# Two small-head attentions rebuilt: scores in both orientations, transposed probabilities, and one stretch of value products per group of four heads

## The chip, the cores and the metric

The kernel runs on one core of a Trainium2 chip. The metric is the device time of one execution in microseconds (us), from three runs each. The engines are named as the profile names them: PE is TensorE (its matmuls), PEld its weight loads, DVE is VectorE, ACT is ScalarE, POOL is GpSimd and SP is SyncE, which here only issues DMAs (its rows are marked SPq).

## What is computed

A network of four layers over 2 sequences of 512 tokens, 256 features, each layer an attention-like block and a feed-forward block, each with a layer norm before it and its result added to x. Two of the attentions have 16 heads of 16 features: that of layer 0 (with a bias on its output) and that of layer 2 (keys and values through a latent of 64, and a factor of 1.5 on scores closer than 64 positions). Cut to what matters:

```python
q, k, v = (x @ W).reshape(b, s, 16, 16).transpose(0, 2, 1, 3)   # for Wq, Wk, Wv
scores = einsum('bhqd,bhkd->bhqk', q, k)
scores = where(causal, scores, -inf)         # layer 2: scores * 1.5 where |q - k| < 64
attn = softmax(scores * scale, axis=-1)
ctx = einsum('bhqk,bhkd->bqhd', attn, v).reshape(b, s, 256)
x = x + ctx @ Wo + bo                        # layer 2 has no bo
```

## The kernel before

The program is eight parts in order (layer 0 attention, layer 0 experts, layer 1 scan and MLP, layer 2 attention and experts, layer 3 attention and MLP). A barrier of all engines stands between two parts. Ahead of them `make_constants` lets POOL build masks and identities while x is loaded; it ends in a barrier too.

Both small-head attentions are one function, `attention`. It begins with the layer norm and a transpose of x (`Front`), and PE projects q and k in eight tiles of 128 features by 512 tokens (L332), then v (L338). Each q and k tile is split into three bf16 parts that add up to the float32 value (class `Split`: ACT rounds at L183 and L186, DVE takes the rest at L196 and L201), so that one bf16 matmul over 8 stacked products of parts, 128 rows in all, gives scores of float32 quality. For that stacking the parts go to DRAM (`store_parts`, L290) and come back per head in the stacked order (`load_head`, L300): six DMAs per head, for q and for k two of 48 rows and one of 32 rows, each row 1024 bf16 (2 KB). The source of a DMA is three (or two) blocks of 16 rows; the target is 48 (or 32) partitions. There are two buffers, one per head of a pair.

The main loop has 8 turns of two heads; a head has 8 units, one per query tile of 128 in either sequence. Per unit:

- PE makes the scores of 128 queries by n keys (n is 128 to 512, L353) and adds the causal mask with a matmul of the identity (L356).
- DVE takes the row maximum from PSUM (L476); in layer 2 it first multiplies the near scores by 1.5 (L472).
- ACT takes the exponential of the score less the maximum, with the row sum (L426).
- PE transposes the float32 probabilities (L363); ACT copies them as f16 (L436) and DVE makes the f16 remainder (L482).
- PE multiplies both f16 halves with v (L373). After 8 units DVE adds the parts and divides by the row sums (L489 to L494).

SP loads the next head into a buffer once its scores of the turn before are all made (L315). After the loop PE transposes the context (L398) and multiplies with the output weights (L405), and DVE adds to x (L515).

SP issues its DMAs in the order of the program. At the start of layer 0 that is: x, then the 31 weight loads of `early_loads` (of all layers, the two weights of the last MLP, `l3_fc` and `l3_proj`, among them), two stores of 3 MB that fill the buffers of the expert rows with blanks (L535), and only then the stores and loads of the attention. Layer 3's attention begins with sums over `l3_fc` and `l3_proj` (class `Ternary`: ACT at L2025 and L2028, PE at L2034), which stand ahead of PE's first transposes.

## Time and profile before

| | us |
|---|---|
| median of three runs | 1717.94 (1709.68 to 1720.74) |
| the profiled execution | 1705.83 |
| its span, first to last instruction | 1704.1 |
| layer 0: first score matmul to first output transpose | 66.71 to 229.88 |
| layer 2: first score matmul to first output transpose | 705.38 to 888.36 |

How to read it: the span is what the rows' times are counted in, from its first instruction. A row of the timeline has a start, a duration, an engine, a line, what is written and read, a count, and in brackets the idle time of the engine before it with what ended it. In the windows view PEclk is the granted share of TensorE's full clock (0.50 is 1.2 GHz, 1.00 is 2.4 GHz), "DMA share" is the mean busy share of 16 DMA engines and GB/s what they moved.

### The profile page before, as it was taken

How to read it: one execution, taken by the hardware profiler on the slowest of the kernel's cores; microseconds unless marked ns; L12 is line 12 of the kernel's file. 1: busy time of each engine (PE TensorE's matmuls, PEld its weight loads, DVE VectorE, ACT ScalarE, POOL GpSimd, SP SyncE). 2: the span in 40 equal slices, each digit the busy share in tenths (PEclk: the TensorE clock that was granted, in tenths of full speed). 3: DMA queues.
4: the chain of work that ended last, by engine and by line, in shares of the span. 5: the costliest groups of instructions: out<-in, count | busy, mean ns of one | idle time of the engine just before them, and what ended most of it. 6: DMA issues, size and time to landing. Idle time of an engine off the chain costs nothing. (4 is left out here: it accounts for less than half of the span.)

```text
span 1704.1 us, 24979 instructions
## 1 busy us (share of the span) xinstructions
PE 1262.8 (74%) x7926; PEld 975.4 (57%) x7926; DVE 912.1 (54%) x2108; ACT 773.6 (45%) x1792; POOL 370.3 (22%) x725
## 2 busy tenths in 40 slices
PE   6366762773978595666666997888389999999967
PEld 3244441552445483344445886777367878888756
DVE  6377752444657645789976446666333332332234
ACT  4367731662432241666653336676243333333323
POOL 2000003552015400000001404555113434333110
PEclk9689985886889697878887999999789999999988
DMA  9411103562000000211102605876400000000000
GB/s 294 164 54 53 56 3 110 164 190 75 1 1 0 1 1 1 107 50 46 46 24 93 202 32 208 303 279 226 173 13 1 1 1 1 0 0 1 1 1 25
DMA packets 73542, 127.86 MB, mean 75 GB/s; under 512 B 12512, under 2 KB 51248, under 8 KB 69744
## 3 DMA queue, kind: packets, MB, share of 16 engines
q1 hardware_dynamic: 69712, 116.39, 20.3%
q0 software_dynamic: 3744, 10.39, 1.6%
q8 instruction: 45, 0.74, 0.2%
q14 instruction: 41, 0.34, 0.1%
HBM read 102.77 MB, written 23.99 MB: 74 GB/s over the span
## 5 line engine op out<-in xcount | busy, mean ns | idle before, releaser
L363 PE MATMUL psum<-ident,layer_attention_work 128*128 128x128 f32 x640 | 142.1, 327 | 89.9 <-DVE layer_attention_work L482 82.8
L363 PEld LDWEIGHTS psum<-ident,layer_attention_work 128*128 128x128 f32 x640 | 78.7, 158 | 153.4 <-ACT layer_attention_work L426 74.6
L476 DVE TENSOR_REDUCE layer_attention_work<-psum 128x1 f32<-128x128 f32 (+3 forms) x256 | 125.2, 489 | 60.5 <-PE psum L356 55.2
L436 ACT ACTIVATE layer_attention_work<-psum 128x128 f16<-128x128 f32 (+3 forms) x256 | 111.8, 437 | 91.7 <-PE psum L373 90.3
L426 ACT ACTIVATE layer_attention_work<-psum,layer_attention_work 128x128 f32<-128x128 f32 (+3 forms) x256 | 134.2, 524 | 38.2 <-DVE layer_attention_work L476 37.8
L2342 ACT ACTIVATE layer_attention_probs<-psum 128x512 f32<-128x512 f32 x128 | 76.4, 597 | 159.4 <-PE psum L2282 156.8
L2293 PEld LDWEIGHTS psum<-layer_attention_kv,layer_attention_probs 128*128 128x128 f32 x1024 | 133.2, 191 | 16.1 <-issue 5.2
L2293 PE MATMUL psum<-layer_attention_kv,layer_attention_probs 128*128 128x129 f32 x1024 | 135.7, 276 | 1.9 <-DVE layer_attention_o_tok L2399 1.6
L2282 PE MATMUL psum<-layer_attention_qT,layer_attention_kT 128*128 128x512 f32 x384 | 129.9, 446 | 1.4 <-DVE layer_attention_kT L2385 1.4
L938 PE MATMUL psum<-layer_experts_gu_parts,layer_experts_row_parts 128*128 128x512 f32 (+2 forms) x552 | 126.6, 375 | 1.0 <-DVE layer_experts_gu_parts L748 1.0
L482 DVE TENSOR_TENSOR layer_attention_work<-psum,layer_attention_work 128x128 f16<-128x128 f32 (+3 forms) x256 | 123.6, 483 | 5.5 <-ACT layer_attention_work L436 3.5
L353 PE MATMUL psum<-layer_attention_big 128*128 128x128 bf16 (+3 forms) x256 | 84.7, 332 | 55.8 <-DMA layer_attention_big<-qk_parts 55.7
L963 PE MATMUL psum<-layer_experts_down_parts,yer_experts_hidden_parts 128*128 128x256 f32 (+1 forms) x483 | 78.8, 309 | 59.0 <-DVE yer_experts_hidden_parts L1213 59.0
L815 POOL COPY layer_experts_rows<-token_number 128x8 f32<-128x8 f32 x2 | 0.4, 198 | 557.9 <-POOLq L2796 557.9
L761 POOL TENSOR_TENSOR layer_experts_down_parts<-arena,layer_experts_down_parts 128x1280 fp32r<-128x1280 f32 x25 | 74.2, 2968 | 164.8 <-ACT layer_experts_down_parts L755 98.8
L963 PEld LDWEIGHTS psum<-layer_experts_down_parts,yer_experts_hidden_parts 128*128 128x128 f32 (+1 forms) x483 | 65.5, 200 | 74.4 <-DVE yer_experts_hidden_parts L1213 71.0
L938 PEld LDWEIGHTS psum<-layer_experts_gu_parts,layer_experts_row_parts 128*128 128x128 f32 x552 | 95.9, 201 | 11.7 <-DVE layer_experts_gu_parts L748 1.2
L748 DVE TENSOR_TENSOR layer_experts_gu_parts<-arena,layer_experts_gu_parts 128x1280 fp32r<-128x1280 f32 x50 | 77.1, 1580 | 15.7 <-ACT layer_experts_gu_parts L744 15.7
L373 PEld LDWEIGHTS psum<-layer_attention_qkv,layer_attention_work 128*128 128x128 f16 x1280 | 79.8, 106 | 7.9 <-DVE layer_attention_work L482 2.1
L373 PE MATMUL psum<-layer_attention_qkv,layer_attention_work 128*128 (+1 forms) x1280 | 79.4, 191 | 1.6 <-DVE layer_attention_work L482 1.6
L2282 PEld LDWEIGHTS psum<-layer_attention_qT,layer_attention_kT 128*128 128x128 f32 x384 | 66.0, 191 | 19.3 <-issue 10.5
L1195 DVE TENSOR_TENSOR layer_experts_row_parts<-psum,layer_experts_row_parts 128x256 fp32r<-128x256 f32 x46 | 19.5, 425 | 101.4 <-ACT layer_experts_row_parts L1034 101.4
(343 smaller groups left out, 2752.4 us busy)
## 6 DMA issues: line engine op xcount, KB each, us to landing
arena<-in_l_gu SPq DMA_DIRECT2D x25, 1280.0 KB, 7.2
arena<-in_l_down SPq DMA_DIRECT2D x25, 640.0 KB
layer_attention_big<-qk_parts SPq DMA_DIRECT2D x128, 96.0 KB
layer_experts_ring<-in_l_gu SPq DMA_DIRECT2D x23, 352.0 KB, 3.3
qk_parts<-layer_attention_big SPq DMA_DIRECT2D x8, 768.0 KB, 8.4
grouped_rows<-layer_attention_blank SPq DMA_DIRECT2D x2, 3059.0 KB, 22.6
layer_experts_work<-grouped_rows SPq DMA_DIRECT2D x46, 128.0 KB, 4.0
layer_attention_big<-qk_parts SPq DMA_DIRECT2D x64, 64.0 KB
```

Source lines behind the costliest of these rows:

```text
L353: pe.matmul(S_BANKS[k % 4][:, 0:n], stacked[:, slot, 0, q0:q0 + P], stacked[:, slot, 1, b * SEQ:b * SEQ + n], start=True, stop=False)
L363: last = pe.transpose(T_BANKS[k % 2][:, m * P:(m + 1) * P], probs[:, k % 2, m * P:(m + 1) * P], c.ident)
L373: last = pe.matmul(C_BANKS[k // QTOK][:, at:at + PARTS3 * HD], p[:, k % 2, m * P:(m + 1) * P], v_parts[:, b * SEQT + m, bass.ds(h, 1), :, ...
L426: act.activation(probs[:, k % 2, 0:n], S_BANKS[k % 4][:, 0:n], ACT.Exp, bias=negmax[:, k % 4:k % 4 + 1], accum_out=rowsum[:, k // QTOK, b ...
L436: act.activation(hi[:, k % 2, 0:n], T_BANKS[k % 2][:, 0:n], ACT.Copy)\
L476: dve.tensor_reduce(negmax[:, at], S, AX.X, ALU.max, negate=True)\
L482: dve.tensor_tensor(lo[:, k % 2, 0:n], T_BANKS[k % 2][:, 0:n], hi[:, k % 2, 0:n], ALU.subtract).then_inc(s["lo_ready"], 1)
L748: dve.tensor_tensor(gu_part(i, 1, kk), raw_gu_piece(i, kk), as_f32(gu_part(i, 0, kk)), ALU.subtract).then_inc(gu_split, 1)
L938: last = pe.matmul(gu_out(b, lo, hi), row_parts[:, b % 2, a, kk, :], gu_part(SH + b, w_, kk)[:, lo:hi], start=(n == 0), stop=(n == len(ste ...
L963: last = pe.matmul(Y_BANK[:, 0:D], turned[0:size, a, n, :], down_part(SH + b, w_, n), start=(n == 0 and j == 0), stop=(n == NCH - 1 and j ...
L2282: last = pe.matmul(bank[3 + v % 2][:, :], kT[:, b, x, m * P:(m + 1) * P], qT[:, b, y, j, :], start=(p == 0), stop=(p == len(PASSES) - 1))
L2293: last = pe.matmul(O[i // 2][:, i % 2, :], probs[:, v % 4, i * P:(i + 1) * P], kv[:, b, m, L3D:2 * L3D + 1], start=(m == 0 and i % 2 == 0) ...
```

## The change

It rewrites `attention`. The work is now 8 groups per attention, a group being four heads of one sequence. In step s of the new loop PE does three things on three groups: row-wise scores of group s (only for the maxima), column-wise ("turned") scores of group s-1, and the value products of group s-2.

- Scores are made twice, queries by keys as before and keys by queries. DVE takes maxima of the first (L551; in layer 2 one `tensor_tensor_reduce` multiplies and reduces, L547). The maxima of a group are split in two bf16 halves, transposed by PE (L397), copied by ACT, and subtracted from the turned scores by PE with 40 matmuls of 128 columns against a selector `pick` (L388). In layer 2 DVE multiplies the near turned scores too (`widen`). ACT then takes the exponential of 512 columns at a time, straight into the float32 operand of the value products: no transposes of probabilities, no f16 halves, no row sums on ACT.
- The value products (L408) are float32: v of one head, padded to 32 columns with a column of ones that gives the row sum, is the stationary operand; four heads write four column tiles of 32 (`tile_position`); the 16 products of a group stand in one stretch. ACT copies the result, PE turns it back (four transposes), DVE divides.
- v is no longer split. The stacked operands come per group: 24 DMAs, for every head, and for q and k, two of 48 rows and one of 32 rows, each row 512 bf16 (1 KB); one semaphore per group, three buffers in a ring.
- Only 7 of the 31 early loads stay ahead of the attention's stores. The blanks (now four DMAs: zeros, and ten words per row) and the other loads follow the last group's loads (`later_loads`). `l3_fc` and `l3_proj` move into shared memory and are loaded at the start of layer 3's attention, ahead of its own weights.
- POOL makes three more constants (`causalT`, `bandT`, `pick`) before the first barrier.

Core of the diff:

```diff
+            def load_group(g):
+                b, hg = GROUPS[g]
+                if g >= STACK_RING:
+                    sp.wait_ge(s["st_main"], SPG * (g - STACK_RING + 1))
+                for a in range(2):
+                    for i in range(PARTS3):
+                        n = min(PARTS3, 8 - PARTS3 * i)
+                        rows = c.parts_dram[a][:, hg*HEADS4*HD:(hg+1)*HEADS4*HD, b*SEQ:(b+1)*SEQ]
+                        src = rows[0:n] if a == 0 else rows[i:i + 1].to_broadcast([n, HEADS4*HD, SEQ])
+                        for j in range(HEADS4):
+                            sp.dma_start(stacked[at:at + n * HD, g % STACK_RING, j, a, :],
+                                         src[:, j * HD:(j + 1) * HD, :])
...
+                for j in range(HEADS4):
+                    last = pe.matmul(C_BANK[j * VW:(j + 1) * VW, m * P:SEQ],
+                                     v32[:, b * SEQT + m, hg * HEADS4 + j, :],
+                                     pt[:, g % 2, j, PT_AT[m]:PT_AT[m] + n], start=(m == 0),
+                                     tile_position=(0, j * VW))
...
+            for step in range(NG + 2):
+                for j in range(HEADS4):
+                    if 1 <= step <= NG:
+                        turned_scores(step - 1, j)
+                    if step < NG:
+                        scores(step, j)
+                    if step >= 2 and j == 2:
+                        for m in range(SEQT):
+                            values(step - 2, m)
+                    if 1 <= step <= NG:
+                        if j == 0:
+                            turn_maximum(step - 1)
+                            pe.wait_ge(s["m_copied"], step)
+                        less_maximum(step - 1, j)
+                    if j == 1 and step >= 3:
+                        turn_context(step - 3)
...
+            pool.memset(c.pick[:, :, :], 0.0).then_inc(made, 1)
...
+            sp.dma_start(c.l3_fc, c.dram["l3_fc"]).then_inc(c.l3_mlp_loaded, 16)
+            sp.dma_start(c.l3_proj, c.dram["l3_proj"]).then_inc(c.l3_mlp_loaded, 16)
             sp.dma_start(wk, c.dram["l3_wk"]).then_inc(s["wkv_loaded"], 16)
```

SP before, from the end of the early loads in layer 0 (`qk_parts` is the DRAM buffer of the parts, `layer_attention_big` holds parts and stacked operands):

```order
L2692 DMA l_proj<-in_l_proj 128x1280
L535 DMA grouped_rows<-layer_attention_blank 128x23x266 x2
L290 DMA qk_parts<-layer_attention_big 128x3x1024 x2
L300 DMA layer_attention_big<-qk_parts 48x1x1024 x2
L300 DMA layer_attention_big<-qk_parts 32x1x1024
L300 DMA layer_attention_big<-qk_parts 48x1x1024 x2
L300 DMA layer_attention_big<-qk_parts 32x1x1024
```

SP now, from the end of its seven early loads:

```order
L626 DMA l_router<-in_l_router 128x16
L276 DMA qk_parts<-layer_attention_big 128x3x1024 x2
L291 DMA layer_attention_big<-qk_parts 48x1x512 x8
L291 DMA layer_attention_big<-qk_parts 32x1x512 x4
L291 DMA layer_attention_big<-qk_parts 48x1x512 x8
L291 DMA layer_attention_big<-qk_parts 32x1x512 x4
```

The first store has moved ahead of the blanks and of 24 loads; a group's 24 loads are half as long in a row and four times as many as a head's six.

PE before, one unit after the other in the loop of layer 0, from the first unit of a head on (waits in brackets are the semaphores that the instruction waits for):

```order
L353 MATMUL psum<-layer_attention_big 128x128 [waits l0a_probs_ready,l0a_head_loaded1]
L356 MATMUL psum<-causal,identb 128x128
L363 MATMUL psum<-ident,layer_attention_work 128x128 [waits l0a_probs_ready,l0a_lo_ready]
L363 MATMUL psum<-ident,layer_attention_work 128x128 x3
L373 MATMUL psum<-layer_attention_qkv,layer_attention_work 128x48 [waits l0a_lo_ready]
L373 MATMUL psum<-layer_attention_qkv,layer_attention_work 128x48
```

PE now, in the first head of step 2 of layer 0 (L370 and L373 are turned scores, L353 and L355 row-wise scores, L397 turns the maxima, L388 subtracts them):

```order
L370 MATMUL psum<-layer_attention_big 128x128
L373 MATMUL psum<-causalT,identb 128x128
L353 MATMUL psum<-layer_attention_big 128x512 [waits l0a_max_done,l0a_stack_loaded2]
L355 MATMUL psum<-causal,identb 128x128
L353 MATMUL psum<-layer_attention_big 128x128 [waits l0a_max_done]
L355 MATMUL psum<-causal,identb 128x128
L353 MATMUL psum<-layer_attention_big 128x384
L355 MATMUL psum<-causal,identb 128x128
L397 MATMUL psum<-identb,layer_attention_work 128x128 [waits l0a_m_split]
L388 MATMUL psum<-layer_attention_work,pick 128x128 [waits l0a_m_copied]
L388 MATMUL psum<-layer_attention_work,pick 128x128 x7
```

Behind the wait for a group's loads there stands, in PE's order, the subtraction for the group before it, and later in the same step the value products of the group before that.

## Rows read from the trace of the kernel before

**Rows 1.** Timeline of SP: stores (L290) and loads (L300) of parts.

```profile
35.97 10.41 SPq L290 DMA_DIRECT2D qk_parts<-layer_attention_big  x2
55.46 8.96 SPq L300 DMA_DIRECT2D layer_attention_big<-qk_parts  x12
...
78.80 131.48 SPq L300 DMA_DIRECT2D layer_attention_big<-qk_parts  x84
...
694.39 9.03 SPq L300 DMA_DIRECT2D layer_attention_big<-qk_parts  x12
```

**Rows 2.** Timeline of PE: first scores of layers 0 and 2, first output transposes.

```profile
66.71 0.27 PE L353 MATMUL psum<-layer_attention_big 128*128 128x128 bf16 x1 [26.78 <-DMA layer_attention_big<-qk_parts]
...
229.88 0.69 PE L398 MATMUL psum<-ident,layer_attention_work 128*128 128x128 f32 x2 [1.04 <-DVE layer_attention_work L494]
...
705.38 0.27 PE L353 MATMUL psum<-layer_attention_big 128*128 128x128 bf16 x1 [9.38 <-DMA layer_attention_big<-qk_parts]
...
888.36 0.69 PE L398 MATMUL psum<-ident,layer_attention_work 128*128 128x128 f32 x2 [1.04 <-DVE layer_attention_work L494]
```

**Rows 3.** Windows: engines' busy us, PEclk, DMA share, GB/s.

```profile
0.80:6.00 5.20, 0.00 (x0) 0.00 (x0) 0.00 (x0) 1.28 (x1) 4.60 (x12) 1.00 0.68 209
...
55.00:64.00 9.00, 0.00 (x0) 0.00 (x0) 0.00 (x0) 0.00 (x0) 0.00 (x0) 0.50 0.14 51
64.00:72.00 8.00, 5.07 (x29) 3.65 (x30) 3.53 (x9) 3.85 (x13) 0.00 (x0) 0.51 0.62 233
...
99.00:119.00 20.00, 13.96 (x154) 9.81 (x154) 15.89 (x40) 15.35 (x50) 0.00 (x0) 0.91 0.15 53
```

**Rows 4.** Groups by line, both attentions: busy us, mean ns, idle before.

```profile
L426 ACT ACTIVATE layer_attention_work<-psum,layer_attention_work 128x128 f32<-128x128 f32 (+3 forms) x256 | 134.2, 524 | 38.2 <-DVE layer_attention_work L476 37.8
L476 DVE TENSOR_REDUCE layer_attention_work<-psum 128x1 f32<-128x128 f32 (+3 forms) x256 | 125.2, 489 | 60.5 <-PE psum L356 55.2
L482 DVE TENSOR_TENSOR layer_attention_work<-psum,layer_attention_work 128x128 f16<-128x128 f32 (+3 forms) x256 | 123.6, 483 | 5.5 <-ACT layer_attention_work L436 3.5
L436 ACT ACTIVATE layer_attention_work<-psum 128x128 f16<-128x128 f32 (+3 forms) x256 | 111.8, 437 | 91.7 <-PE psum L373 90.3
L426 ACT ACTIVATION_READ_ACCUMULATOR layer_attention_work<-psum,layer_attention_work 128x1 f32 x256 | 51.7, 202 | 0.0
L472 DVE TENSOR_TENSOR psum<-psum,band 128x192 f32<-128x192 f32 (+1 forms) x128 | 43.7, 342 | 16.5 <-PE psum L356 16.4
```

**Rows 5.** Timeline: rates of PE in layer 0; a 512-column exponential (layer 3).

```profile
32.85 7.07 PE L338 MATMUL psum<-arena,xnT 128*128 128x256 f32 x32
...
122.26 0.32 PE L353 MATMUL psum<-layer_attention_big 128*128 128x384 bf16 x1
122.42 0.22 PE L356 MATMUL psum<-causal,identb 128*128 128x128 bf16 x1
...
L2342 ACT ACTIVATE layer_attention_probs<-psum 128x512 f32<-128x512 f32 x128 | 76.4, 597 | 159.4 <-PE psum L2282 156.8
```

**Rows 6.** Timeline: constants on POOL, first work on DVE, last split before the stores.

```profile
1.08 0.53 POOL L2723 MEMSET zerob<- 128x512 bf16 x1
...
2.96 0.60 POOL L2734 TENSOR_SCALAR_AFFINE_SELECT band<-band 128x512 f32<-128x512 f32 x1
...
6.06 2.71 DVE L121 BATCH_NORM_STATS2 stats<-x 128x6 f32<-128x256 f32 x8 [6.06 <-DMA x<-in_x]
...
29.14 0.68 DVE L201 TENSOR_TENSOR layer_attention_big<-layer_attention_work,layer_attention_big 128x512 bf16<-128x512 f32 x1
...
690.19 0.68 DVE L201 TENSOR_TENSOR layer_attention_big<-layer_attention_work,layer_attention_big 128x512 bf16<-128x512 f32 x1
```

**Rows 7.** Start of layer 3's attention; a 1280 KB load (KB, us to landing).

```profile
1222.23 1.27 ACT L2025 ACTIVATE ttention_ternary_scratch<-l_fc 128x1280 f32<-128x1280 f32 x1 [18.30 <-PEq L2796]
...
1225.94 3.54 PE L141 MATMUL psum<-ident,layer_attention_xn 128*128 128x128 f32 x16 [0.31 <-DVE layer_attention_xn L129]
...
arena<-in_l_gu SPq DMA_DIRECT2D x25, 1280.0 KB, 7.2
```

More of the change, by code:

```diff
@@ L159 @@
 PARTS3 = 3
[L160 to L162 removed]
+L0_LOADS = 7
+ATTENTION_WORDS = 2 * 4 * 1280 + 3 * 4 * SEQ
 class Split:
@@ new lines, in less_maximum @@
+            def less_maximum(g, j):
+                for step, kind in steps_of(j):
+                    at = SPG * g + step
+                    if band:
+                        pe.wait_ge(s["st_banded"], at + 1)
+                    ST = ST_BANKS[at % 4]
+                    for jj, off in pair_of(j, kind):
+                        for m, col in BLOCKS_OF[kind]:
+                            for i in range(m, SEQT):
+                                lo = off + col + (i - m) * P
+                                last = pe.matmul(ST[:, lo:lo + P], c.pick[:, jj * SEQT + i, :],
+                                                 m_rows[:, g % 2, :], start=False, stop=True,
+                                                 skip_group_check=True)
+                    last.then_inc(s["st_ready"], 1)
@@ L448, in _, with copy_maximum @@
-            turns(act, step)
+            for q in range(NT // 2):
+                act.wait_ge(s["v_done"], q + 1)
+                act.activation(v32[:, 2 * q:2 * q + 2, :, 0:HD], c.bank[4 + q][:, :]
+                               .rearrange("p (t h d) -> p t h d", t=2, h=NH), ACT.Copy)\
+                    .then_inc(s["v_copied"], 1)
+            act.wait_ge(s["v_padded"], 1)
+            def copy_maximum(g):
+                act.wait_ge(s["m_turned"], g + 1)
+                act.activation(m_rows[:, g % 2, :], T_BANK[:, 0:P], ACT.Copy).then_inc(s["m_copied"], 1)
@@ new lines, in copy_context @@
+            def copy_context(g):
+                act.wait_ge(s["pv_done"], g + 1)
+                if g >= 1:
+                    act.wait_ge(s["ctx_turned"], g)
+                act.activation(ctxs, C_BANK[:, :], ACT.Copy).then_inc(s["ctx_copied"], 1)
+            for step in range(NG + 2):
+                for j in range(HEADS4):
+                    if 1 <= step <= NG:
+                        if j == 0:
+                            copy_maximum(step - 1)
+                        exp(step - 1, j)
+                if step >= 2:
+                    copy_context(step - 2)
@@ L513, in _ @@
+            for step in range(NG + 2):
+                for j in range(HEADS4):
+                    if 1 <= step <= NG and band:
+                        widen(step - 1, j)
+                    if step < NG:
+                        maximum(step, j)
+                    if j == 1 and step >= 3:
+                        context(step - 3)
+                if step < NG:
+                    split_maximum(step)
+            context(NG - 1)
             for t in range(NT):
                 dve.wait_ge(s["out_done"], t + 1)
-                dve.tensor_tensor(c.x[:, t, :], c.x[:, t, :], c.bank[2 + t % 2][:, 0:D],
+                dve.tensor_tensor(c.x[:, t, :], c.x[:, t, :], OUT_BANKS(t)[1][:, 0:D],
```

435 lines of the change are left out of this document (242 added, 193 removed).

## The prediction, made before the changed kernel ran

> **What bounds the kernel now.** I read the windows first, to find the two small-head attentions, then the timeline of SP and PE in them, then the groups by line, and last the starts of layers 0 and 3. The change leaves the other stages alone, so only these places count.
>
> The loop of layer 0 runs from 66.7 to 229.9 us, 163 us or 20.4 per turn of two heads; that of layer 2 from 705.4 to 888.4, 183 us or 22.9 per turn [rows 2]. The reader is to see three prices in the groups by line [rows 4]. ACT: 134.2 + 51.7 + 111.8 = 297.7 us for 32 heads, 9.3 per head, 18.6 per turn. DVE: 125.2 + 123.6 = 248.8, 7.8 per head or 15.6 per turn, and in layer 2 another 43.7 / 16 = 2.7 per head, with the division 23 per turn. So ACT comes first in layer 0 and DVE in layer 2. But a third resource stands close behind: the loads of the stacked operands. With nothing else in flight (55 to 64 us) 12 pending loads move 51 GB/s at a DMA share of 0.14; the two stores right behind them reach 233 GB/s at 0.62; in the loop it is 53 GB/s at 0.15 [rows 3]. The loads thus keep only 2 to 3 of the 16 DMA engines busy, however many wait. A head's six loads, first issue to first score, take 66.7 - 55.5 = 11.2 us in layer 0 and 705.4 - 694.4 = 11.0 in layer 2 [rows 1, 2]. Per busy engine that is 53 / (0.15 x 16) = 22 GB/s. I read the share as follows (an estimate: 0.167 of 16 is the mean if it holds): a load of three blocks of 16 rows runs on three engines, one of two blocks on two, so the busiest engine gets 16 rows of every load: 12 x 16 x 2 KB = 393 KB per turn, 18 us at 22 GB/s. That is 90% of layer 0's turn.
>
> **The change, part by part.**
>
> *Loads, the term that decides.* A group moves what a turn moved: 24 loads x 16 rows x 1 KB, again 393 KB on the busiest engine, in rows half as long. Bounds: the same rate per byte gives 18.1 us per group; the same time per row (2 KB / 22 GB/s, 94 ns, 384 rows) would give 36. The nearest row is the load of x and the first weights, rows of 1 KB: 209 GB/s at a share of 0.68, 19.2 GB/s per busy engine [rows 3], or 20.5 us per group. I take 20.5 and think 19 to 23 likely. SP's issue does not bind: 8.96 us for 12 [rows 1] is 0.75 each, 18 us per group, if a shorter row issues no slower.
>
> The Trainium skill, in "DMA: Bandwidth & Descriptors", section "Specifications", puts the smallest transfer that runs at line rate at 512 B. By that 1 KB rows would cost nothing extra and the group would take 18.1 us; the row at 19.2 against 22 GB/s speaks against it. It is the first rival below.
>
> *Engines, which become cover.* ACT per group: ten exponentials of 597 ns [rows 5] and three copies, about 7.3 us against 18.6 per turn. DVE: the maxima stay at 7.8 per group; with split and division 8.7 in layer 0. In layer 2 the multiplication with the reduction is not in the trace: between the price of a reduction alone (7.8) and reduction plus multiplication (15.6); a pass over the elements costs 0.48 whichever operation it is (L476, L482 [rows 4]), so I take 7.8. `widen` adds ten steps of 192 to 384 columns, 5.1 by the same rows; 14 in all. PE: 384 columns take 0.16 us [rows 5], 0.417 ns per column, so two orientations of 7168 columns are 6.0, 40 subtractions at 0.06 are 2.4, four transposes 0.4, and about 2 us of round trips (maxima to DVE to PE to ACT to PE): 10.8 plus the value products V. V: 16 products of 256 float32 columns take 7.07 [rows 5], so a group's 5120 columns are 8.8 one after the other, and 2.2 if all four column tiles run side by side. The row shows 32 records for 16 products, two passes each; if a tile's second pass waits for its first, only neighbours overlap and half remains. I take 5.
>
> The Trainium skill, "TensorE: Matmul & The Clock Gate", section "Measured speedup vs the span model", gives 2.38x for three column tiles; with four in proportion V would be 2.8. No row of this trace has a column tile. Six V stand on the path, so by it the sum would be 13 us lower.
>
> A step is then about 16 us in layer 0 and 18 in layer 2 (DVE starves while V runs), both under 20.5. So each step waits for its group's loads, and what ACT and DVE gain is hidden behind them. A saving on an engine counts only where no load is waited for: in the tail.
>
> *Wait and tail.* PE's wait for a group's loads holds up the subtraction of the group before and the value products before that; ACT's exponentials and DVE's `widen` wait with them. So after the last group lands almost all of step 7 and the whole of steps 8 and 9 remain. Layer 0: 10.3 + V, then 7.6 + V (no row-wise scores), then 3.5 + V (last exponentials, V, copy, turn): 21.4 + 3V = 36.4, and 2 for a clock at 1.2 GHz after the idle time (PEclk is 0.50 to 0.51 at 55 to 72 us [rows 3]): 38.4. Layer 2: 13 + V, 10 + V, 3.5 + V and 2: 43.5.
>
> *Start of layer 0.* The stores no longer queue behind blanks and weights. The fourth split ends at 29.8 [rows 6]; in layer 2 the loads start 3.5 us after that point (690.9 to 694.4 [rows 1, 6]), so 33.3. Against it POOL makes `pick` before the first barrier: a memset of 512 bf16 takes 0.53 and a select 0.60 [rows 6], so 2048 columns about 1.9 for the memset and 1.9 for each of two selects by slope, with the small masks 7.3; DVE's start moves from 6.06 to about 12, +6. Loads begin at 39.4 instead of 55.5.
>
> *Sum.* Layer 0: 39.4 + 1.7 (latency) + 8 x 20.5 + 7 (the stores of the other half stand in SP's queue between groups 1 and 2, behind their loads, and must land first) + 38.4 = 250.5 against 229.9: +20.6. Layer 2: 694.4 + 1.7 + 164 + 7 + 43.5 = 910.6 against 888.4: +22.2.
>
> *Layer 3.* ACT's sums start with its barrier at 1222.2 [rows 7] and now wait for 1280 KB: 7.2 to landing [rows 7], of which 0.6 is hidden by DVE's norm; PE's transposes stand behind them: +6.6.
>
> *At nothing.* The later loads and blanks (some 11 MB, 36 us at 300 GB/s) follow the last group's issue near 203 us and run beside the tail; the expert part that needs the blanks begins after 260. If SP were late there, the barrier would wait; bounded by 0 to 10. The dropped split of v lay in idle time.
>
> Total: 20.6 + 22.2 + 6.6 = +49. The profiled execution would go from 1705.8 to 1755; it lies 12 under the median of the runs, 1717.9, so the forecast for the median is 1767.
>
> **The rivals.**
>
> 1. *No price for short rows, and column tiles side by side.* T = 18.1, V = 2.2: -16 x 2.4 = -38 and -6 x 2.8 = -17, total -6, so 1712. For it: the byte count is unchanged; against it: the 19.2 GB/s row.
> 2. *The loads leave the path (faster).* If 24 loads with rows of 1 KB spread wider than before and are issued at 0.35 us, a group lands in 10 us and the steps end by the engines. Layer 0: 49 + 8.3 + 7 x 15.8 + 12.6 + 8.5 = 189, -41. Layer 2: 704 + 8.3 + 7 x 18 + 15 + 8.5 = 862, -26. With +6.6: 1658. It decides from T below 16.4 (16 x 4.1 takes the sum to -17). Against it: two or three blocks per load, as before, and 51 GB/s whatever waits.
> 3. *DVE takes the place of the loads in layer 2.* If the fused multiply and maximum costs 15.6, DVE has 21.6 per step, 25 with V: 8 x 4.5 and 10 more in the tail, 1813. Against it: the equal passes of L476 and L482.
> 4. *The one stretch does not overlap.* V = 8.8: 6 x 3.8 = +23, 1790; a case of the forecast's own range.
>
> **How the numbers follow.** Forecast (with rival 4) 0.65, rival 1 0.15, rival 2 0.10, rival 3 0.10. A measurement of this kernel tells about 1% (17 us) from no change: faster 0.10, same 0.15, slower 0.75. The forecast's own range, T 19 to 23 and V 2.2 to 8.8, is 1726 to 1830 at its ends and 1735 to 1805 mostly; with rival 1 below and rival 3 above the 8 in 10 reach from 1710 to 1812.
>
> **What would show each step.** PE in both loops waits for the loads, once per step, some 4 us; DMA share 0.13 to 0.17 and about 50 GB/s throughout; groups land 20.5 us apart. First loads in layer 0 near 39; DVE's first work near 12; PE's first transposes in layer 3 some 6.6 us after where they were. V between 2.2 and 8.8 in the stretch of L408. The prediction is wrong if the DMA share in the loops is over 0.25, or if PE's waits there are for DVE or ACT and not for DMA; then the engines set the step and the time falls below 1717.

## The result, and the profile after

| | before | after |
|---|---|---|
| median of 15 runs each | 1712.01 us (1697.93 to 1728.59) | 1697.03 us (1689.46 to 1709.30) |
| ratio of the runs | | 0.9922, interval 0.9897 to 0.9946 |
| span of the profiled execution | 1704.1 | 1688.5 |

The kernel became faster by 0.8%, where 2.9% slower was forecast. The time lies below the range given. The gap between the two spans, 15.6 us, is made up in five places, to within 0.2 us: layer 0 from start to its first output transpose -10.75, from there to layer 2's loads -4.1, layer 2 from its loads to its first output transpose -10.0, from there to layer 3 -1.5, and layer 3 from its start to its first scores +10.6.

The timeline of SP after, stores (L276) and loads (L291) of parts; the rows that answer to it are [rows 1]:

```profile
30.17 3.81 SPq L276 DMA_DIRECT2D qk_parts<-layer_attention_big  x2
37.09 33.87 SPq L291 DMA_DIRECT2D layer_attention_big<-qk_parts  x48
...
79.81 103.56 SPq L291 DMA_DIRECT2D layer_attention_big<-qk_parts  x144
...
679.53 34.23 SPq L291 DMA_DIRECT2D layer_attention_big<-qk_parts  x48
```

The reader is to see that 48 loads are issued in 33.9 to 34.2 us, 0.71 each, and 144 in 103.56, 0.72 each: 16.8 to 17.3 us for the 24 of a group. The loads of layer 0 begin at 37.09 in place of 55.46 [rows 1]. SP nearly always issues, but not quite: the view of its waits from 79 to 185 us has two in which it waits for a buffer that PE still reads (us in total, times, longest):

```profile
SPq L291 <- PE psum L373: 1.2, 2, 0.7
```

The timeline of PE after, the first scores of groups 0, 6 and 7 of layer 0, the value products of group 6, the first output transpose, and the last two for layer 2 (group 7); [rows 2] answer to it:

```profile
58.57 0.58 PE L353 MATMUL psum<-layer_attention_big 128*128 128x512 bf16 x1 [14.89 <-DMA layer_attention_big<-qk_parts]
...
171.87 0.39 PE L353 MATMUL psum<-layer_attention_big 128*128 128x512 bf16 x1 [2.69 <-DMA layer_attention_big<-qk_parts]
...
189.52 0.54 PE L353 MATMUL psum<-layer_attention_big 128*128 128x512 bf16 x1 [2.84 <-DMA layer_attention_big<-qk_parts]
...
208.71 2.36 PE L408 MATMUL psum<-layer_attention_big,layer_attention_qkv 128*32 128x512 f32 x32
...
219.13 0.38 PE L433 MATMUL psum<-ident,layer_attention_work 128*128 128x128 f32 x2
...
832.17 0.61 PE L353 MATMUL psum<-layer_attention_big 128*128 128x512 bf16 x1 [3.45 <-DMA layer_attention_big<-qk_parts]
...
863.47 0.38 PE L433 MATMUL psum<-ident,layer_attention_work 128*128 128x128 f32 x2
```

Every group waits for its loads, 16 times, as forecast; in the full steps for 1.9 to 3.5 us. Groups 6 and 7 begin 17.65 us apart, not 20.5. The landings fall behind the issues: group 2's first scores start 3.9 us after its last load was issued (100.95 against 97.08), group 7's 6.2 us after (189.52 against 183.37). The 16 value products of a group (32 records) take 2.36 us, not 5.

Two steps after, one of layer 0 and one of layer 2, in the windows view ([rows 3] are of before):

```profile
154.23:171.87 17.64, 13.79 (x142) 9.21 (x142) 7.83 (x20) 6.09 (x12) 0.00 (x0) 0.90 0.19 61
779.26:796.90 17.64, 13.62 (x141) 9.01 (x141) 12.66 (x50) 6.09 (x12) 0.00 (x0) 0.90 0.19 60
```

PE, DVE and ACT are busy for 13.8, 7.8 and 6.1 us of a step of 17.6, so the loads set its length. The DMA share is 0.19 and not above 0.25: no more engines take part than forecast. It is what three engines of 16 give that are busy throughout (0.19 x 16 = 3.0), and a load of three blocks was taken to run on three.

Groups by line after; DVE's fused multiply and maximum is L547, its accumulator read the second row; [rows 4] hold the reduction and the multiplication that it replaces:

```profile
L547 DVE CUSTOM_DVE_ANT_0 psum<-psum,band 128x512 f32<-128x512 f32 (+3 forms) x128 | 58.9, 519 | 52.3 <-PE psum L355 52.1
L547 DVE DVE_READ_ACCUMULATOR2_ANT layer_attention_work<- 128x1 f32 x128 | 17.8, 139 | 0.0
```

The fused operation costs 519 + 139 = 658 ns, 10.5 us for the 16 of a group: between the two bounds (7.8 and 15.6), nearer to the lower.

Layer 3's start after (its first load, ACT's first sum, PE's transposes, key projections, scores), and then the same places before, beyond [rows 7]:

```profile
1195.82 0.35 SPq L2544 DMA_DIRECT2D arena<-in_l_fc  x1
1201.38 1.27 ACT L2127 ACTIVATE ttention_ternary_scratch<-arena 128x1280 f32<-128x1280 f32 x1 [23.67 <-DMA arena<-in_l_proj]
1204.63 3.81 PE L141 MATMUL psum<-ident,layer_attention_xn 128*128 128x128 f32 x16
1209.14 2.07 PE L2342 MATMUL psum<-arena,xnT 128*128 128x128 f32 x8 [0.69 <-ACT xnT L150]
...
1241.15 1.65 PE L2384 MATMUL psum<-layer_attention_qT,layer_attention_kT 128*128 128x512 f32 x3 [1.41 <-DVE layer_attention_kT L2487]
```

```profile
1222.20 0.35 SPq L2442 DMA_DIRECT2D arena<-in_l_wk  x1
1230.16 1.16 PE L2240 MATMUL psum<-arena,xnT 128*128 128x128 f32 x8 [0.69 <-ACT xnT L150]
1256.89 1.65 PE L2282 MATMUL psum<-layer_attention_qT,layer_attention_kT 128*128 128x512 f32 x3 [1.41 <-DVE layer_attention_kT L2385]
```

The transposes come 8.8 us behind SP's first load, before 3.7: +5.1, where +6.6 was forecast. The scores come 45.3 behind it, before 34.7: another 5.5 us, because the first projections in between ran at 1.2 GHz (2.07 us in place of 1.16; a granted clock of 0.50 from 1209 to 1220 us, before 1.00 from 1230 to 1237).

### The profile page after: what moved, and what is told of

The parts are those of the page before. It is cut to its first block and busy times, and to the rows that moved or that the text cites. A ratio compares the mean times of both kernels' runs of the same rounds, so it can differ in the third digit from the quotient of the medians.

```text
span 1688.5 us, 22286 instructions
## 1 busy us (share of the span) xinstructions
PE 1256.2 (74%) x7750; PEld 960.1 (57%) x7750; DVE 780.9 (46%) x1916; ACT 623.7 (37%) x1208; POOL 376.6 (22%) x738
## 5 line engine op out<-in xcount | busy, mean ns | idle before, releaser
L353 PE MATMUL psum<-layer_attention_big 128*128 128x384 bf16 (+3 forms) x256 | 74.0, 353 | 117.1 <-DMA layer_attention_big<-qk_parts 100.2
L499 ACT ACTIVATE layer_attention_big<-psum 128x512 f32<-128x512 f32 x160 | 85.1, 597 | 127.6 <-PE psum L388 123.8
L1040 PE MATMUL psum<-layer_experts_gu_parts,layer_experts_row_parts 128*128 128x512 f32 (+2 forms) x552 | 122.8, 366 | 1.0 <-DVE layer_experts_gu_parts L850 1.0
L353 PEld LDWEIGHTS psum<-layer_attention_big 128*128 128x128 bf16 x256 | 27.9, 109 | 147.6 <-DMA layer_attention_big<-qk_parts 67.7
L551 DVE TENSOR_REDUCE layer_attention_work<-psum 128x1 f32<-128x512 f32 (+3 forms) x128 | 55.0, 485 | 100.9 <-PE psum L355 100.5
L547 DVE CUSTOM_DVE_ANT_0 psum<-psum,band 128x512 f32<-128x512 f32 (+3 forms) x128 | 58.9, 519 | 52.3 <-PE psum L355 52.1
L2384 PEld LDWEIGHTS psum<-layer_attention_qT,layer_attention_kT 128*128 128x128 f32 x384 | 65.9, 191 | 19.3 <-issue 10.5
L370 PE MATMUL psum<-layer_attention_big 128*128 128x128 bf16 (+3 forms) x256 | 69.2, 339 | 1.0 <-ACT layer_attention_big L499 1.0
L978 PE MATMUL psum<-layer_experts_x_parts,layer_experts_gu_parts 128*128 128x512 f32 x240 | 62.7, 414 | 4.0 <-DVE layer_experts_work L1251 4.0
L2406 PE MATMUL psum<-layer_attention_wo,layer_attention_oT 128*128 128x256 f32 (+1 forms) x256 | 61.4, 383 | 4.3 <-DVE x L2509 3.4
L2352 PE MATMUL psum<-layer_attention_wq,xnT 128*128 (+1 forms) x128 | 62.6, 616 | 0.0
```

Of the source, the lines that this page charges most:

```text
L353: pe.matmul(S[:, lo:lo + n], stacked[:, r, jj, 0, i * P:(i + 1) * P], stacked[:, r, jj, 1, 0:n], start=True, stop=False)
L370: pe.matmul(ST[:, lo:lo + n], stacked[:, r, jj, 1, m * P:(m + 1) * P], stacked[:, r, jj, 0, m * P:SEQ], start=first, stop=False, skip_grou ...
L499: act.activation(into, got, ACT.Exp).then_inc(s["exp_done"], 1)
L978: last = pe.matmul(bank[2 * (k % 2) + m][0:size, :], gu_part(s, a, kk)[:, m * INTER + at:m * INTER + at + size], x_parts[:, b, kk, half * ...
L1040: last = pe.matmul(gu_out(b, lo, hi), row_parts[:, b % 2, a, kk, :], gu_part(SH + b, w_, kk)[:, lo:hi], start=(n == 0), stop=(n == len(ste ...
L2352: last = pe.matmul(Q[:, :], c.xnT[:, k, t * P:(t + 1) * P], wq[:, k, bass.ds(g * L3R * L3D, L3R * L3D)], start=(k == 0), stop=(k == DC - 1))
```

## The experiments

Two numbers for the pace of the loads nearly coincide in the trace after: SP's 24 issues, 17.3 us, and the rows on the busiest DMA engine, 16 of every load, 384 per group, which need 17.7 at some 46 ns each (1 KB at the 22 GB/s that the prediction read from [rows 3]). The theories of the first expectations are these two, and a third, that the engines set the step.

**Each load cut over 16 engines.** Each load of a group takes a block of 16 rows with the features outermost, for two heads at a time (q) or four (k):

```diff
-                        src = rows[0:n] if a == 0 else rows[i:i + 1].to_broadcast([n, HEADS4 * HD, SEQ])
-                        for j in range(HEADS4):
-                            sp.dma_start(stacked[at:at + n * HD, g % STACK_RING, j, a, :],
-                                         src[:, j * HD:(j + 1) * HD, :])
+                    for q in range(8):
+                        part = q % PARTS3 if a == 0 else q // PARTS3
+                        src = c.parts_dram[a][part, hg * HEADS4 * HD:(hg + 1) * HEADS4 * HD,
+                                              b * SEQ:(b + 1) * SEQ].rearrange("(j d) s -> d j s", j=HEADS4)
+                        for j in range(0, HEADS4, step):
+                            sp.dma_start(stacked[q * HD:(q + 1) * HD, g % STACK_RING, j:j + step, a, :],
+                                         src[:, j:j + step, :])
```

> As many loads of stacked operands per group as now (24), the same bytes and the same rows of 1 KB, but each load is cut with the 16 features outermost, so that its rows can go to 16 DMA engines and not to three or two. Theory 1 (the loads are bound by the busiest DMA engine, 384 rows of 46 ns, 17.7 us per group): the engines leave the path, SP's issue (24 x 0.71 = 17.1 us) is next, so groups land 17.1 to 17.3 us apart, the first group lands 2 to 3 us after its last issue instead of 4.5, and the time goes down by 5 to 15 us. Theory 2 (SP's issue is the bound): groups stay 17.1 to 17.6 apart and the time stays within 5 us. Theory 3 (the engines' own chains set the step): nothing changes.

Measured 1615.95 us, ratio to before 0.9445 (0.9405 to 0.9485). SP's first 48 loads, in the timeline:

```profile
37.09 23.64 SPq L290 DMA_DIRECT2D layer_attention_big<-qk_parts  x48
```

The issue itself became shorter with the new form, 0.49 in place of 0.71 us, which no theory had said, so groups came 12.5 us apart and the engines' own step was reached. The run shows that the loads were worth 81 us, but it relieves both candidates at once.

**Sixteen loads per group.** The same, four heads in every load (`step = 4` for q and k).

> One load for all four heads per block of 16 rows: 16 loads per group instead of 24, features outermost (16 DMA engines), same bytes and rows. Theory 1 and theory 2 both say that a group now lands in 16 x 0.71 = 11.4 us plus latency, and that the steps are then set by the engines, about 15 us in layer 0 and 15.5 in layer 2: 6 steps x 2.5 less per attention, the first two groups together 12 us earlier, some 25 to 30 us per attention, 1635 to 1650 against 1697. Theory 3 (step set by the engines already): at most the 7 us of the first landing per attention, 1680. If the issue of such a load takes twice as long (it has twice the descriptors of a small one), T is 20 or more and the time goes up.

Measured 1588.29 us, ratio 0.928 (0.9234 to 0.9326), 6.4% below the changed kernel; later runs build on it. SP's first 32 loads in the timeline, and three steps of layer 0 and of layer 2 in the windows view, from the start of a stretch of value products to that of the third after it:

```profile
39.56 16.08 SPq L289 DMA_DIRECT2D layer_attention_big<-qk_parts  x32
```

```profile
91.13:131.30 40.17, 36.01 (x425) 24.25 (x423) 23.48 (x61) 17.95 (x36) 0.00 (x0) 1.00 0.30 88
685.59:727.88 42.29, 36.02 (x426) 24.26 (x424) 37.07 (x151) 17.95 (x36) 0.00 (x0) 1.00 0.27 76
```

The steps are 13.39 us in layer 0 (40.17 / 3) and 14.10 in layer 2, PE is busy for 36 us of three steps and runs at full clock throughout, against 0.90 in the steps of the changed kernel. The expectation (1635 to 1650) had put the engines' step at 15, the old step less PE's wait; without the waits the granted clock rose as well. An issue for four heads, 64 rows, takes 0.50 us, no more than the mixed ones of the run before.

**Half of the loads issued by POOL.** Form as in the change; heads 2 and 3 from POOL, counted on a semaphore of their own:

```diff
-                        for j in range(HEADS4):
-                            sp.dma_start(
+                        for j in range(half, half + 2):
+                            q.dma_start(
```

> The same 24 loads, but the 12 of heads 2 and 3 are issued by POOL, which is idle here. SP's issue per group halves to 8.6 us; what the DMA engines move stays the same. Theory 1 (busiest DMA engine): groups still land 17 to 18 us apart while SP waits, and the time stays within 1%. Theory 2 (SP's issue): groups land 9 to 12 us apart where the buffers allow it, PE's waits for loads go, the time falls by 30 us or more. If POOL needs over 1.4 us for each issue, it is the bound itself and the time rises: the trace will show its share.

Measured 1613.87 us, ratio 0.9431 (0.9397 to 0.9465). The timelines of SP and POOL, and a window with both at work:

```profile
38.68 17.62 SPq L294 DMA_DIRECT2D layer_attention_big<-qk_parts  x24
...
38.97 14.64 POOL L294 DMA_DIRECT2D layer_attention_big<-qk_parts  x24 [25.12 <-DMA qk_parts<-layer_attention_big]
```

```profile
41.00:51.00 10.00, 4.26 (x20) 3.42 (x18) 0.10 (x1) 1.79 (x3) 10.00 (x18) 0.95 0.50 122
```

The time fell as theory 2 says, but the DMA share rose from 0.19 to 0.50: POOL's loads go to many engines, so this run too relieves both. SP's issues kept 0.73 us each beside POOL's.

**Three groups loaded, five not.** SP stops after group 2; the ring's contents are used again.

```diff
-            for g in range(2, NG):
-                load_group(g)
+            load_group(2)
```

> Leaves out the loads of groups 3 to 7 in both attentions (the ring's old contents are used again, so the output is not the reference's). What remains is the engines' own step. Theories 1 and 2: the steps 3 to 7 shrink from 17.6 to about 15 us in layer 0 (17.6 less PE's wait of 2.3 to 3.2) and 15.3 in layer 2, 5 x 2.6 + 5 x 2.3 = 25 us less: 1672. Theory 3: no change. The price of DVE's fused multiply and maximum shows in layer 2's step alone.

Measured 1656.83 us, ratio 0.9692 (0.9639 to 0.9746). Two stretches of value products in the timeline:

```profile
109.17 2.36 PE L407 MATMUL psum<-layer_attention_big,layer_attention_qkv 128*32 128x512 f32 x32
122.56 2.36 PE L407 MATMUL psum<-layer_attention_big,layer_attention_qkv 128*32 128x512 f32 x32
```

Steps of 13.39 us without any loads in them: this is the engines' own step, and the spread loads reach it. It lies below the 15 expected. That the whole is slower than with spread loads comes from the first three groups, which arrive as late as in the changed kernel.

**A quarter of the loads issued by ACT.** Form as in the change; head 3 from ACT's hardware queue.

```diff
+                if 1 <= step and step + 1 < NG:
+                    loader[0](step + 1, act, (3,), act_loaded)
                 if step >= 2:
                     copy_context(step - 2)
```

> The changed kernel's own 24 loads in their own form (three or two blocks of 16 rows), but the 6 of head 3 are issued by ACT, through a hardware queue like SP's. SP's issue per group falls to 18 x 0.72 = 13 us and ACT, busy for 6 of 17.6 us, has room for 6 x 0.72. Theory 1 (busiest DMA engine, 384 rows of 46 ns): the same few engines still get the same rows, groups land 17.6 us apart as before, PE's waits stay, 1690 to 1700. Theory 2 (SP's issue): steps fall to 13.4 us in layer 0 and 14.1 in layer 2, the steps measured where loads were spread or left out, 1620 to 1640. Between the two if ACT's rows go to other engines than SP's: then the DMA share rises above 0.19.

Measured 1787.08 us, ratio 1.0481 (1.0406 to 1.0556): outside every expectation. The edit has a fault of its own: ACT issues group s+1 only behind its exponentials of step s, so PE waits a whole latency in each step, and steps take 27.4 us. The first two groups, where ACT was free, can be read. In the timeline: SP's loads while both queues issue, SP's loads after that, ACT's beside the first, and PE's first scores of group 1; then a window.

```profile
43.44 7.04 SPq L294 DMA_DIRECT2D layer_attention_big<-qk_parts  x10
...
50.52 11.15 SPq L294 DMA_DIRECT2D layer_attention_big<-qk_parts  x8
...
43.58 7.22 ACTq L294 DMA_DIRECT2D layer_attention_big<-qk_parts  x9
...
75.90 0.61 PE L358 MATMUL psum<-layer_attention_big 128*128 128x512 bf16 x1 [7.98 <-DMA layer_attention_big<-qk_parts]
```

```profile
44.00:54.00 10.00, 0.00 (x0) 0.00 (x0) 0.00 (x0) 0.11 (x1) 0.00 (x0) 0.74 0.18 61
```

For 7 us the two queues issue side by side without holding each other up: SP's 10 loads take 0.70 us each, as alone, and ACT's 9 take 0.80 on average, the first of 1.40 among them. From 50.5 us on SP's loads take 1.39 each, though ACT has issued its last by 54.7. Through all this neither share nor GB/s rises (0.19 and 63 in this stretch of the changed kernel), and group 1's scores start at 75.90 us, where the changed kernel has 76.11. So twice the pace of issue brought the data no earlier, as theory 1 says: here the few DMA engines set the pace, and not SP. The long issues fit that. By 50.5 us 28 loads had been issued, which at 16 rows of 46 ns each are 20.6 us of work for the busiest engine (an estimate from these rows), and 13.6 us had passed.
**Rows of half the length.** Form, number and rows as in the change; from group 3 on each row ends after 256 columns.

```diff
+                            cols = SEQ if g < STACK_RING else SEQ // 2
-                            sp.dma_start(stacked[at:at + n * HD, g % STACK_RING, j, a, :],
+                            sp.dma_start(stacked[at:at + n * HD, g % STACK_RING, j, a, 0:cols],
```

> The changed kernel with its 24 loads in their own form, but from group 3 on each row is cut to its first 256 columns (512 bytes in place of 1 KB; the other half of the operand keeps what an earlier group left, so the output is not the reference's). It separates two readings of the 17.65 us between landings that the runs so far leave open, since 384 rows of 46 ns (17.7) and 24 issues of 0.72 (17.3) nearly coincide. If the bytes on the few DMA engines set the pace (both queues then share it, as where ACT issued a quarter), the pace falls by nearly half and steps 3 to 7 go to the engines' own 13.39 and 14.10 us: 1697 - 5 x (4.26 + 3.55) = 1658 or less. If writing the descriptors of this form sets it (48 or 32 rows, whatever their length), groups still land 17.2 us apart and the time stays at 1690 to 1697.

Measured 1685.93 us, ratio 0.9847 (0.9805 to 0.989). SP's loads of groups 2 to 7, the first scores of groups 6 and 7, and the step before them in the windows view:

```profile
79.41 102.15 SPq L292 DMA_DIRECT2D layer_attention_big<-qk_parts  x144
```

```profile
166.26 0.61 PE L354 MATMUL psum<-layer_attention_big 128*128 128x512 bf16 x1 [3.55 <-DMA layer_attention_big<-qk_parts]
183.49 0.39 PE L354 MATMUL psum<-layer_attention_big 128*128 128x512 bf16 x1 [1.62 <-DMA layer_attention_big<-qk_parts]
```

```profile
149.25:166.26 17.01, 12.18 (x141) 8.08 (x141) 7.83 (x20) 6.09 (x12) 0.00 (x0) 0.96 0.11 32
```

With half the bytes (32 GB/s, share 0.11) SP still needed 0.71 us for each issue, now without a wait for buffers, and the step shortened only from 17.65 to 17.0 and 17.2, not to 13.39. Group 7's scores start 1.9 us after the last issue (183.49 against 181.56), not 6.2. So with half the bytes the issue is the bound. In the changed kernel, by this run and the one before, the rows on the busiest DMA engines set the step, and the issue of this form stands 0.4 to 0.6 us below them.

**Value products head by head.** On the 16 spread loads; `values` had four heads inside a key block, and has four key blocks inside a head now.

```diff
-                        for m in range(SEQT):
-                            values(step - 2, m)
+                        values(step - 2)
...
+                for j in range(HEADS4):
+                    for m in range(SEQT):
```

> On top of the 16 spread loads (1588 us, steps of 13.39 and 14.10): the value products of a group still stand in one stretch, but head by head, so that neighbours use the same 32 columns of TensorE. If the 2.36 us of the stretch come from four column tiles running side by side, V goes to 8.8 us (5120 columns x 2 passes at the rate of layer 0's projections), and where PE is the bound every step grows by 6.4: 16 x 6.4 = 102, 1690. If PE has slack in the steps, less: about 1640. If the tiles overlap whatever the order, V stays 2.4 and the time 1588.

Measured 1665.33 us, ratio 0.9734 (0.9659 to 0.9809). Two stretches in the timeline:

```profile
77.61 6.94 PE L406 MATMUL psum<-layer_attention_big,layer_attention_qkv 128*32 128x512 f32 x32
95.59 6.94 PE L406 MATMUL psum<-layer_attention_big,layer_attention_qkv 128*32 128x512 f32 x32
```

The stretch grew by 6.94 - 2.36 = 4.58 us and the step by 17.98 - 13.39 = 4.59; 16 x 4.58 = 73 of the 77 us measured. So the interleaving by heads makes the stretch short, and PE is the bound once loads are not. 8.8, the serial price, was not reached.

**Value products in two stretches.** On the 16 spread loads; key blocks 0 and 1 behind head 2, 2 and 3 behind head 3.

```diff
-                    if step >= 2 and j == 2:
-                        for m in range(SEQT):
+                    if step >= 2 and j == 2:
+                        for m in (0, 1):
+                            values(step - 2, m)
+                    if step >= 2 and j == 3:
+                        for m in (2, 3):
                             values(step - 2, m)
```

> On top of the 16 spread loads: the 16 value products of a group stand in two stretches (8 behind head 2, 8 behind head 3) in place of one. If each change between column tiles and the full array costs PE a drain that matters, each step grows by 0.3 to 1 us, 1593 to 1604. If it costs nothing that can be seen, 1588 within 5. The tail may gain up to 1 us per attention or lose as much, since the context is copied later.

Measured 1588.7 us, ratio 0.9293 (0.9222 to 0.9364): not to be told from its base in the time. In the timeline a step is 90.75 - 77.11 = 13.64 us, 0.25 more than with one stretch:

```profile
77.11 1.71 PE L406 MATMUL psum<-layer_attention_big,layer_attention_qkv 128*32 128x512 f32 x16
81.83 0.86 PE L406 MATMUL psum<-layer_attention_big,layer_attention_qkv 128*32 128x256 f32 x16
90.75 1.71 PE L406 MATMUL psum<-layer_attention_big,layer_attention_qkv 128*32 128x512 f32 x16
```

One stretch is thus worth some 4 us in all (16 x 0.25, an estimate from these rows), and probably none of it in the changed kernel, where PE waits for loads in each step; this was not run there.

**All early loads first.** The change's order of SP's queue undone:

```diff
-              c.l0_wo, 1.0 / HD ** 0.5, Before(), c.l0_bo, False, lambda sp: layer0_loads(sp, c),
-              lambda sp: later_loads(sp, c), routing_constants)
+              c.l0_wo, 1.0 / HD ** 0.5, Before(), c.l0_bo, False,
+              lambda sp: (layer0_loads(sp, c), later_loads(sp, c)), lambda sp: None, routing_constants)
```

> The changed kernel with one part undone: all early loads and the blanks stand ahead of the attention's stores again. If the order of SP's queue is worth what the traces show (first group load at 37.1 us instead of 55.5, less what POOL's constants cost), layer 0 starts its first scores 15 to 20 us later and the time is 1710 to 1717. If the weights and blanks would have been through in time anyway, 1697. What the tail gives back by having no later loads beside it is at most 2 us.

Measured 1731.39 us, ratio 1.0151 (1.0082 to 1.022): 34 us more than the changed kernel, twice what was expected. SP's stores of blanks (less the first of the four, 0.43 us) and the first loads in the timeline:

```profile
31.07 8.11 SPq L638 DMA_DIRECT2D grouped_rows<-blank  x1
39.23 8.41 SPq L636 DMA_DIRECT2D grouped_rows<-zerob  x1
47.68 5.90 SPq L638 DMA_DIRECT2D grouped_rows<-blank  x1
...
68.44 34.33 SPq L291 DMA_DIRECT2D layer_attention_big<-qk_parts  x48
```

The blanks in their new form hold SP for 22.4 us and the loads begin at 68.4, 31 us later than in the changed kernel. So the order alone carries the change over the line: without it the changed kernel is slower than before.

**Sums later in layer 3, selector later in layer 0.** On the 16 spread loads, each alone and both together:

```diff
-            ternary.scalar_sums(act)
-            ternary.scalar_mean(act)
             f.scalar(act)
             for i in range(SEQT):
                 copy_kv(act, 0, 0, i)
+            ternary.scalar_sums(act)
```

```diff
             if extra_pool:
+                pool.memset(c.pick[:, :, :], 0.0).then_inc(c.pick_made, 1)
+                for step in range(2):
+                    pool.wait_ge(c.pick_made, step + 1)
+                    pool.affine_select(out=c.pick[:, :, :], in_=c.pick[:, :, :], compare_op=ALU.not_equal,
```

> On top of the 16 spread loads (1588 us): at the start of layer 3, ACT makes the sums over l3_fc and l3_proj after its copies of the transposes and of the first keys and values, not ahead of them, and PE takes their mean after the first query projections. If the wait for the 1280 KB costs the start of layer 3 (PE's first transposes 8.8 us behind the block's start in place of 3.7) and a colder clock behind it (four key projections of 2.07 us in place of 1.13, queries 9.15 in place of 7.03), up to 10.6 us come back: 1578. If the clock stays low anyway, 3 to 5: 1584. If the two sums (2.9 us of ACT) only move into the way of the squares, nothing.

> On top of the 16 spread loads: POOL makes the selector of the subtraction after the first barrier, beside layer 0's norm, where PE needs it some 40 us later. If POOL's memset and two selects before the barrier hold up the whole start (1.79 + 2 x 2.0 = 5.8 us), DVE starts at 5.9 in place of 11.7 and the time falls by 5.8: 1582. If the weight loads, which follow the same barrier, are late then, or POOL slows DVE while both work, 2 to 4. If x lands no earlier than 11 us, nothing.

> The 16 spread loads with both: sums later in layer 3 and the selector after the first barrier. The two places lie far apart, so their gains add: 1588 - 10.6 - 5.8 = 1572 if each is whole, 1580 if the clock in layer 3 stays low.

Measured 1584.09 (ratio 0.9246, 0.9211 to 0.9281), 1593.41 (0.9283, 0.9237 to 0.9328) and 1585.17 us (0.924, 0.9209 to 0.9271); their base had 0.928 (0.9234 to 0.9326). None differs from it by more than the intervals, so only the traces speak. Layer 3 with the sums later, then with the sums as they were (the run with the selector later):

```profile
1092.92 0.35 SPq L2542 DMA_DIRECT2D arena<-in_l_fc  x1
1096.65 3.84 PE L141 MATMUL psum<-ident,layer_attention_xn 128*128 128x128 f32 x16 [22.28 <-DVE layer_attention_xn L129]
```

```profile
1090.98 0.35 SPq L2550 DMA_DIRECT2D arena<-in_l_fc  x1
1099.93 3.81 PE L141 MATMUL psum<-ident,layer_attention_xn 128*128 128x128 f32 x16
1104.43 1.16 PE L2348 MATMUL psum<-arena,xnT 128*128 128x128 f32 x8 [0.69 <-ACT xnT L150]
```

The transposes come back to 3.7 us behind the block's start, so the wait for 1280 KB is what the change cost there. But the second fence shows the wait (8.95 us) with the projections at full clock (1.16 us): the colder clock does not follow from the wait alone, as the expectation had it, and what decides it stays open. POOL and DVE in the run with the selector later:

```profile
9.92 1.96 DVE L70 TENSOR_SCALAR inv<-rstd 128x8 int32<-128x8 int32 x1
...
12.11 1.90 DVE L73 SCALAR_TENSOR_TENSOR newton<-newton,rstd 128x8 f32<-128x8 f32 x1
...
9.85 4.16 POOL L318 TENSOR_SCALAR_AFFINE_SELECT pick<-pick 128x2048 bf16<-128x2048 bf16 x2
```

DVE started 5.4 us earlier, but two operations of 0.17 to 0.3 us took 1.96 and 1.90 while POOL's selects ran. PE's first transposes came 1.9 us earlier (16.38 against 18.24 in the base). The stores of parts began at 30.65, where the base had 32.64 and the run with the sums later 30.10, so no gain is left there that stands out from this scatter.

## Why the prediction was wrong, point by point

Against the changed kernel's own trace, 65 us lie between the forecast (+49.4) and the spans (-15.6).

- **Loads (20.3 + 20.1 of the 65): the step that failed is the size of T.** The prediction said "I take 20.5" for a group, from 384 rows on the busiest engine at 19.2 GB/s. The bound and its count of rows held, the price of a row did not: landings came 17.65 us apart, 46 ns a row or 22 GB/s, which is the price per byte that it had read from the rows of 2 KB. The 19.2 came from a window of other loads that run on all engines (share 0.68), and was not the pace of the busiest engine here. "SP's issue does not bind" held only just: its own 0.75 x 24 = 18 lay well under 20.5, but the measured 16.8 to 17.3 lie right under 17.65, and at half the bytes the issue did bind. From first issue to the last group's first scores layer 0 took 189.5 - 37.1 = 152.4 us where 172.7 was forecast, layer 2 152.6: eight groups at 2.85 us less are 22.8, and the first latency and the bubble took back 2.5. The rule that the prediction cites from the Trainium skill, "DMA: Bandwidth & Descriptors", section "Specifications", made T 18.1 for rows of 1 KB; the 17.65 agree with it.
- **V (15.8): mis-sized.** Taken as 5, measured 2.36 us, the lower bound (2.2). By the prediction's estimate from the Trainium skill, "TensorE: Matmul & The Clock Gate", section "Measured speedup vs the span model", it would have been 2.8; the measurement went below that. The stated doubt, that a tile's second pass holds up its neighbours, is not borne out in the interleaved order.
- **Tails.** 38.4 forecast and 219.1 - 189.5 = 29.6 measured, 43.5 and 863.5 - 832.2 = 31.3. Three V each explain 7.9; the other 0.9 and 4.3 were not taken apart; DVE's busy time in layer 2, 12.7 us per step against 14, points to a part of it.
- **Start of layer 0 (2.3).** Loads at 37.09, forecast 39.4; DVE's start at 11.68, forecast about 12. The bubble of 7 us between groups 1 and 2 came: they begin at 76.11 and 100.95, 24.8 us apart, 7.2 over the pace.
- **Layer 3.** +5.1 against +6.6 for the wait, but +10.6 to the first scores, with the clock, which the sum did not hold.
- **At nothing.** The stretches between attentions became 5.6 us shorter, which the sum had at nothing. The outputs of the attentions now run behind a busy PE; that this is the reason was not tried.
- **The mechanism held.** PE waits for loads once per step, and that hides what ACT and DVE gained: taking the loads off the path gave 81 and 109 us. That is the second rival's case, which needed T below 16.4; the kernel as changed does not meet it, the spread loads do, and went below its 1658. The third rival fell (658 ns fused), the fourth too (V 2.36). The first, 1712, with a chance of 0.15, came nearest, with its T of 18.1 and V of 2.2, and for the causes that it named; it still lies 15 us above the measured median. Of the signs given, the DMA share (0.13 to 0.17) was passed a little, at 0.19.

## What to carry to other kernels

Before a stream of small loads is priced by bytes, count its issues and take their duration from the rows of that very form; then ask which of the two bounds would be left if the other went. Here they lay within 4% of each other: halving the bytes of five groups in eight gained 11 us, and a form that relieves both gained 81 to 109. Put a dimension of 16 outermost in both access patterns, and let one load carry several heads: 24 loads of 0.71 us became 16 of 0.50, and the step fell from 17.65 to the engines' 13.39. A gain on compute engines is worth reading against the step that remains when the loads are left out, which one run shows.

## What was not expected of the hardware

- The duration of a load's issue depends on its form, not on its bytes: 0.71 us for 48 or 32 rows in blocks of three or two with rows of 512 or 1024 bytes, 0.42 to 0.50 for 32 or 64 rows with 16 features outermost. The Trainium skill, "DMA: Bandwidth & Descriptors", section "Why a DMA increments its semaphore by 16 and not by 1", says that a load runs on as many DMA engines as the largest number up to 16 that divides the outermost dimensions of both sides; the DMA shares agree, 0.19 while loads of three or two blocks run (44 to 54 us of the changed kernel) and 0.43 with 16 features outermost (40 to 55 us of the run with 16 loads). Why fewer engines make the issue longer was not tried.
- Two hardware queues issued side by side without slowing each other (0.70 us for SP's loads with ACT's beside them), for 7 us; then, with some 7 us of work queued for the few DMA engines of these loads (the estimate above), an issue took 1.39 us. That the full queue makes the issue long was not tried by itself.
- A POOL operation of 2 us stopped small DVE operations on other data for as long as it ran (1.96 and 1.90 us in place of 0.30 and 0.17). The Trainium skill, "SBUF — State Buffer", section "Who interferes with whom", says that the two share a pair of ports under an exclusive lock, and that a DVE operation contends for it when it has two inputs from that memory or runs in a two-port mode. The second of the two operations has two inputs, and its row agrees; in which mode the first ran the rows do not show.
- Four column tiles side by side took 2.36 us for 5120 float32 columns, and 6.94 head by head.
